# Attention steps at the exact compressed width, with two masked key copies

**Profiler page.** The page is one execution under the profiler, slowest core; times in us unless marked ns, Lnnn a source line. Parts: engine busy times, 40 slices in busy tenths (PEclk is TensorE's granted clock), DMA queues, the critical chain, the costliest instruction groups (busy, mean ns, idle before and its releaser), DMA issues.

```text
span 373.7 us, 12654 instructions
## 1 busy us (share of the span) xinstructions
PE 290.3 (78%) x4683; PEld 247.0 (66%) x4683; DVE 250.9 (67%) x730; ACT 204.1 (55%) x446; POOL 259.1 (69%) x403
## 2 busy tenths in 40 slices
PE   1778496899999999960599799687977978877570
PEld 0655375899999999960245688566766856665560
DVE  6885633333333333412988968999999999999951
ACT  2513536254444545431238867778876987887400
POOL 4277778666656566676679366799988988899720
PEclk9999989699999999995579969989897998999695
DMA  8999772269999999517100125600000000000000
GB/s 263 371 356 361 182 276 80 58 195 273 288 315 326 314 339 325 151 26 195 39 0 0 9 22 41 47 4 20 11 11 11 11 10 11 11 11 11 11 11 21
DMA packets 82331, 46.86 MB, mean 125 GB/s; under 512 B 38638, under 2 KB 80149, under 8 KB 82017
## 3 DMA queue, kind: packets, MB, share of 16 engines
q1 hardware_dynamic: 78912, 41.75, 40.0%
q0 software_dynamic: 3072, 4.25, 3.6%
q10 hardware_dynamic: 288, 0.10, 0.1%
HBM read 36.01 MB, written 10.58 MB: 125 GB/s over the span
## 4 chain that ended last, share of the span: by engine, by line
PE 30%; POOL 23%; DVE 15%; issue 15%; DMA 10%; SPq 2%; ACT 1%; POOLq 1%; DVEq 0%; ACTq 0%
PE psum L1225 28%; POOL rope L554 10%; DVE arena L1142 7%; POOL xs_rows L437 6%; DMA xs_rows<-arena 4%; DVE arena L1150 3%; POOL yt_rows L464 3%; DMA arena<-xs_rows 2%; DMA yt_rows<-arena 2%; POOL arena L554 2%; PE psum L1343 2%; DMA arena<-yt_rows 1%; POOL arena L568 1%; POOL arena L571 1%; SPq L403 1%
## 5 line engine op out<-in xcount | busy, mean ns | idle before, releaser
L1225 PE MATMUL psum<-arena 128*32 128x36 f32 (+9 forms) x3978 | 219.3, 250 | 22.6 <-DVE arena L1150 11.0
L1225 PEld LDWEIGHTS psum<-arena 128*32 128x32 f32 (+3 forms) x3978 | 195.9, 149 | 40.8 <-issue 17.5
L554 POOL TENSOR_TENSOR rope<-rope,arena 128x64 f32<-128x64 f32 x156 | 82.0, 556 | 13.1 <-DVE arena L1142 11.7
L464 POOL DMA_INDIRECT yt_rows<-arena x64 | 60.3, 942 | 37.0 <-issue 20.1
L948 DVE TENSOR_TENSOR arena<-arena,psum 128x224 f32<-128x224 f32 x64 | 24.9, 389 | 59.7 <-ACT arena L679 54.9
L1142 DVE TENSOR_REDUCE arena<-rope 128x4 f32<-128x64 f32 x156 | 47.4, 357 | 3.4 <-ACT rope L782 3.4
L679 ACT ACTIVATE arena<-psum 128x224 f32<-128x224 f32 x64 | 22.9, 357 | 48.2 <-PE psum L1225 45.3
L782 ACT ACTIVATE rope<-psum 128x512 f32<-128x512 f32 (+4 forms) x52 | 36.4, 701 | 20.7 <-DVE arena L1150 12.6
L437 POOL DMA_INDIRECT xs_rows<-arena x32 | 32.5, 1015 | 17.0 <-issue 9.1
L1150 DVE STREAM_TRANSPOSE arena<-rope 128x512 f32<-128x512 f32 (+4 forms) x52 | 43.2, 831 | 0.0
L788 ACT ACTIVATE rope<-rope 128x512 f32<-128x512 f32 (+4 forms) x52 | 38.0, 731 | 5.3 <-POOL rope L554 4.8
(11 more groups left out here) (164 smaller groups left out, 379.1 us busy)
## 6 DMA issues: line engine op xcount, KB each, us to landing
arena<-in_L_ffn_w_dram SPq DMA_DIRECT2D x64, 256.0 KB, 4.5
arena<-in_L_ffn_wo_dram SPq DMA_DIRECT2D x32, 256.0 KB, 5.4
xs_rows<-arena SPq DMA_DIRECT2D x1, 3640.0 KB, 14.5
arena<-xs_rows SPq DMA_DIRECT2D x16, 227.5 KB, 4.8
rope<-in_c_rope_dram SPq DMA_DIRECT2D x1, 2048.0 KB, 9.2
arena<-yt_rows SPq DMA_DIRECT2D x8, 256.0 KB, 4.5
x<-in_L_attn_x_dram SPq DMA_DIRECT2D x4, 256.0 KB, 4.3
yt_rows<-arena POOLq DMA_INDIRECT x64
```

Of the source, the lines that this page charges most:

```text
L464: pool.indirect_dma_start(yt[:, :], bass.IndirectOffsetOnAxis(ap=xg.bitcast(I32)[0:CAP, b, u % QB, D:D + 1], axis=0), ysb[0:CAP, u, :], No ...
L554: pool.tensor_tensor(sl[:, :, lo:hi], sl[:, :, lo:hi], mx[:, s % SR, b, :].unsqueeze(2).to_broadcast([P, HG, hi - lo]), ALU.subtract).then ...
L1225: return pe.matmul(out, lhsT, rhs, start=start, stop=stop, skip_group_check=True)
```

**Starting point.**

| | before |
|---|---|
| median of 3 runs | 377.1 us |
| profiled execution, its own time | 375.57 us |
| its span in the trace | 373.7 us |
| TensorE busy | 290.3 us (78%) |
| VectorE busy | 250.9 us (67%) |
| GpSimd busy | 259.1 us (69%) |
| ScalarE busy | 204.1 us (55%) |

**Computes.**

```python
# q, k after rotary embedding; nb = 128 compressed keys, one per 16 tokens
sc = einsum('bhsd,bhnd->bhsn', q4, ck4) * SCALE
comp_mask = (arange(nb) + 1) * 16 <= arange(s)[:, None]
a_comp = masked_softmax(sc, comp_mask)            # compressed keys
top_idx = top_k(sc.mean(axis=(1, 2)), 2)          # 2 blocks, 8 keys of each
a_sel = masked_softmax(ss, causal_sel & valid)    # 16 selected keys
wmask = (cols <= rows) & (cols > rows - 32)
a_win = masked_softmax(sw, wmask)                 # window of 32 keys
out = g0 * (a_comp @ cv) + g1 * (a_sel @ vs) + g2 * (a_win @ v)
return out @ Wo + bo
```

**Change tried.** The window columns come first in a slot, then the 16 selected ones, then exactly the 2s+1 compressed columns that step s can see. Every head group of a slot has a fixed stride of 224 columns. Columns past the width are zeroed once per slot by GpSimd, before the steps begin, and the turning, which still goes by blocks of 32, reads these zeros. The mask of window and selected keys is one table for each step, loaded as a constant (1,281 KB in place of 408 KB) and filled in place by VectorE for the selected keys; a last column is masked by a product two columns wide. The masked keys come in two copies, by the parity of the block of 32 partitions, in place of four.

```diff
+def branches_at(s):
+    w = WIN + SELN
+    return (WIN, w), (w, w + 2 * s + 1), (0, WIN)
...
-        pt = carve([P, TR, HG * (NKB + 2), 32])
+        pt = carve([P, TR, HG, NKB + 2, 32])
...
+            pool.wait_ge(rope_rd, 4 * NG)
+            for r in range(SR):
+                pool.memset(sc[r][:, :, MV + 2 * r + 1:], 0.0).then_inc(pads_set, 1)
...
             def subtract(s):
-                w = comp_width(s // SPT)
                 pool.wait_ge(mx_set, 3 * (s + 1))
-                sl = sc[s % SR][:, 0:HG * (w + WIN)].rearrange("p (h c) -> p h c", h=HG)
-                for b, (lo, hi) in enumerate(((0, SELN), (SELN, w), (w, w + WIN))):
+                sl = sc[s % SR]
+                for b, (lo, hi) in enumerate(branches_at(s)):
...
-                for h in range(HG):
+                for h in range(2):
                     act.activation(kw[:, h, 32 + g * GW:32 + (g + 1) * GW], k2[:, g * GW:(g + 1) * GW], ACT.Copy,
                                    scale=hm[:, h:h + 1]).then_inc(kw_set, 1)
...
             def take_scores(s):
-                w = comp_width(s // SPT) + WIN
+                w = MV + 2 * s + 1
...
             def exponentials(s):
-                w = comp_width(s // SPT) + WIN
+                w = MV + 2 * s + 1
                 act.wait_ge(sub_set, 3 * (s + 1))
-                act.activation(sc[s % SR][:, 0:HG * w], sc[s % SR][:, 0:HG * w], ACT.Exp, scale=SCALE).then_inc(p_set, 1)
+                act.activation(sc[s % SR][:, :, 0:w], sc[s % SR][:, :, 0:w], ACT.Exp, scale=SCALE).then_inc(p_set, 1)
...
             def turn_probs(s):
-                nb = HG * (comp_width(s // SPT) // 32 + 2)
+                nb = comp_width(s // SPT) // 32 + 2
                 dve.wait_ge(p_set, s + 1)
+                dve.wait_ge(pads_set, 2 + min(s + 1, SR))
...
-                dve.transpose(pt[:, s % TR, 0:nb, :],
-                              sc[s % SR][:, 0:nb * 32].rearrange("p (a b) -> p a b", b=32)).then_inc(pt_set, 1)
+                dve.transpose(pt[:, s % TR, :, 0:nb, :],
+                              sc[s % SR][:, :, 0:nb * 32].rearrange("p h (a b) -> p h a b", b=32)).then_inc(pt_set, 1)
...
             def scores(s):
-                w = comp_width(s // SPT)
+                w = SELN + 2 * s + 1
...
-                    mm(o[:, :, 0:SELN], bfc[r, 0, :], selm[r, s, :].unsqueeze(1).to_broadcast([64, 2, SELN]), stop=False)
+                    mm(o[:, :, 0:MV], bfc[r, 0, :], steps_mask[r, s, :].unsqueeze(1).to_broadcast([64, 2, MV]), stop=False)
-                    mm(o[:, :, w - 32:w + WIN], bfc[r, 0, :], mrow[r].unsqueeze(1).to_broadcast([64, 2, MV]), start=False, stop=False)
+                    mm(o[:, :, WIN + w - 1:WIN + w], bfc[r, 0, :], edge[r].unsqueeze(1).to_broadcast([64, 2, 1]), start=False, stop=False)
-                    mm(o[:, :, 0:w], lhs[r], kc4[r, h:h + 2, 0:w], start=False, stop=False)
+                    mm(o[:, :, WIN:WIN + w], lhs[r], kc2[r, :, 0:w], start=False, stop=False)
-                    ins = mm(o[:, :, w:w + WIN], lhs[r], kw[r, h:h + 2, s * SUB:s * SUB + WIN], start=False)
+                    ins = mm(o[:, :, 0:WIN], lhs[r], kw[r, :, s * SUB:s * SUB + WIN], start=False)
```

More of the change, by code:

```diff
@@ L66 @@
 V_BANK = (5, 3, 5, 5)
-MV = 32 + WIN
-ARENA = 38900
+MV = WIN + SELN
+SCW = KCW + WIN
+ARENA = 34900
 C_ID, C_BM, C_RS, C_HM, C_E, C_THR, C_TRI, C_QP, C_TOK, C_Q4, C_J, C_CV = [
-    sum((128, 4, 2, 4, 64, MAX_ROUNDS - 1, 128, 64, 16, 4, 8)[:i]) for i in range(12)]
+    sum((128, 4, 2, 2, 64, MAX_ROUNDS - 1, 128, 64, 16, 4, 8)[:i]) for i in range(12)]
 C_ONE = C_CV + 4 * P
@@ L139, in recurrent_two_layers @@
         bfc = sb("bfc", [P, 3, P], BF16)
-        mask = sb("mask", [P, 17, MV], BF16)
+        mask = sb("mask", [P, NSUB * MV + 2], BF16)
         rounds_i = sb("rounds_i", [P, 1], I32)
@@ L218, in recurrent_two_layers @@
         k2 = carve([P, S])
-        kw = carve([P, HG, 32 + S])
+        kw = carve([P, 2, 32 + S])
         kc = carve([P, KCW])
-        kc4 = carve([P, HG, KCW])
+        kc2 = carve([P, 2, KCW])
         cv = carve([P, NKB, HG, 2, 4, VR])
-        scw = HG * (KCW + WIN)
+        scw = HG * SCW
         in_rope = 2 * S // scw
@@ L228, in recurrent_two_layers @@
         sc += [sc_more[:, r, :] for r in range(SR - in_rope)]
+        sc = [slot.rearrange("p (h c) -> p h c", h=HG) for slot in sc]
         q4 = carve([P, 2, SPT, 4, SUB])
         mx = carve([P, SR, 3, HG])
-        selm = carve([P, NSUB, SELN], BF16)
+        steps_mask = mask[:, 0:NSUB * MV].rearrange("p (s c) -> p s c", c=MV)
+        edge = mask[:, NSUB * MV:NSUB * MV + 1]
         gates = carve([P, NT, 3])
@@ L253, in recurrent_two_layers @@
         rs = cst[:, C_RS:C_RS + 2]
-        hm = cst[:, C_HM:C_HM + 4]
+        hm = cst[:, C_HM:C_HM + 2]
         iota_e = cst[:, C_E:C_E + E]
@@ L303, in recurrent_two_layers @@
         xsel_set, imp_mm, pos_set, pos_mm = sem("xsel_set"), sem("imp_mm"), sem("pos_set"), sem("pos_mm")
-        kc4_set, selk_set, cv_mm, cv_set, selm_set = (sem("kc4_set"), sem("selk_set"), sem("cv_mm"), sem("cv_set"),
+        kc2_set, selk_set, cv_mm, cv_set, selm_set = (sem("kc2_set"), sem("selk_set"), sem("cv_mm"), sem("cv_set"),
                                                       sem("selm_set"))
@@ L381, in _ @@
             sp.dma_start(rope[:, :, :], c_rope.rearrange("a p s -> p a s")).then_inc(rope_in, 16)
-            sp.dma_start(mask.rearrange("p a b -> p (a b)"), c_mask.bitcast(BF16)).then_inc(mask_in, 16)
+            sp.dma_start(mask[:, :], c_mask.bitcast(BF16)).then_inc(mask_in, 16)
             sp.wait_ge(scattered, 16 * 2 * NT)
@@ L513, in _ @@
             pool.memset(kw[:, :, 0:32], 0.0).then_inc(pads_set, 1)
-            pool.memset(kc4[:, :, SELN + NBLK:], 0.0).then_inc(pads_set, 1)
             pool.memset(xsel[:, :, SELN:], 0.0).then_inc(pads_set, 1)
@@ L748, in _ @@
             act.wait_ge(kc_set, 2)
-            for h in range(HG):
-                act.activation(kc4[:, h, SELN:SELN + NBLK], kc[:, SELN:SELN + NBLK], ACT.Copy, scale=hm[:, h:h + 1]).then_inc(kc4_set, 1)
+            for h in range(2):
+                act.activation(kc2[:, h, SELN:SELN + NBLK], kc[:, SELN:SELN + NBLK], ACT.Copy, scale=hm[:, h:h + 1]).then_inc(kc2_set, 1)
             def spread_q(i, a):
@@ L781, in take_scores @@
                     act.wait_ge(pt_set, s - SR + 1)
-                act.activation(sc[s % SR][:, 0:HG * w].rearrange("p (h c) -> p h c", h=HG),
-                               scores_at(s)[:, :, 0:w], ACT.Copy).then_inc(sc_cp, 1)
+                act.activation(sc[s % SR][:, :, 0:w], scores_at(s)[:, :, 0:w], ACT.Copy).then_inc(sc_cp, 1)
             def exponentials(s):
-                w = comp_width(s // SPT) + WIN
+                w = MV + 2 * s + 1
                 act.wait_ge(sub_set, 3 * (s + 1))
-                act.activation(sc[s % SR][:, 0:HG * w], sc[s % SR][:, 0:HG * w], ACT.Exp, scale=SCALE).then_inc(p_set, 1)
+                act.activation(sc[s % SR][:, :, 0:w], sc[s % SR][:, :, 0:w], ACT.Exp, scale=SCALE).then_inc(p_set, 1)
             def turned_out(i):
@@ L1073, in selected_mask @@
                                        posb[:, 0:SELN].unsqueeze(1).to_broadcast([P, hi - lo, SELN]), ALU.is_ge))
-                dve.tensor_scalar(selm[:, lo:hi, :], selt[:, lo:hi, :], -1.0, -NEG, ALU.add, ALU.mult).then_inc(selm_set, 1)
+                dve.wait_ge(mask_in, 16)
+                dve.tensor_scalar(steps_mask[:, lo:hi, WIN:], selt[:, lo:hi, :], -1.0, -NEG, ALU.add, ALU.mult).then_inc(selm_set, 1)
             values_gates(0)
@@ L1089, in _ @@
             blocks = [dve.value_load(topi[0:1, i:i + 1], min_val=0, max_val=NBLK - 1) for i in range(2)]
-            dve.wait_ge(kw_set, NG * HG)
+            dve.wait_ge(kw_set, NG * 2)
             for i, blk in enumerate(blocks):
-                dve.tensor_copy(kc4[:, :, 8 * i:8 * i + 8], kw[:, :, bass.ds(blk * CB + 32, 8)]).then_inc(selk_set, 1)
+                dve.tensor_copy(kc2[:, :, 8 * i:8 * i + 8], kw[:, :, bass.ds(blk * CB + 32, 8)]).then_inc(selk_set, 1)
             dve.wait_ge(pos_mm, 1)
@@ L1472, in scores @@
                     pe.wait_ge(v2_cp, 4)
+                pe.wait_ge(mask_in, 16)
                 pe.wait_ge(selm_set, 1 if s < SPT else 2)
@@ L1476, in scores @@
                 lhs = q4[:, s // SPT % 2, s % SPT, :, :].rearrange("p a b -> p (a b)")
-                mrow = mask[:, 16 if s == 0 else s % 16, :]
-                both = [(slice(64 * a, 64 * a + 64), 2 * a, scores_at(s)[:, 2 * a:2 * a + 2, :]) for a in range(2)]
-                for r, h, o in both:
-                    mm(o[:, :, 0:SELN], bfc[r, 0, :], selm[r, s, :].unsqueeze(1).to_broadcast([64, 2, SELN]), stop=False)
-                for r, h, o in both:
-                    mm(o[:, :, w - 32:w + WIN], bfc[r, 0, :], mrow[r].unsqueeze(1).to_broadcast([64, 2, MV]), start=False, stop=False)
-                for r, h, o in both:
```

(35 more changed lines are left out.)

**Predicted.** The prediction took VectorE to bound the attention steps from step 8 on and TensorE's products to bound the start; savings of 4.0 + 0.7 = 4.7 us gave 372.4 us, range 369.6 to 375.4 us with 8 chances in 10.

**Effect.** Slower: a run takes 2.7% more time than it did.

The changed kernel took 387.19 us (median of 4 runs, 386.82 to 387.38) against 376.91 us before (375.43 to 377.38): a ratio of 1.027, 95% interval 1.023 to 1.030. It is slower by 10 us. The profiled execution took 387.07 us, its span is 385.3 us. On the chips of the experiments the kernel before scatters, 374.4 to 387.8 us, so the ratios given there compare only runs within 1.5% of the fastest of the same kernel.

A forecast was written before the change was run, and what follows sets the result against it.

The forecast's parts named there:

- VectorE bounds the steps from step 8 on: Attention steps from step 8: VectorE busy 43.48 us in each of two 44 us stretches, with three maxima and one turning per step.
- shorter maxima save 4.0 us there: Maximum over compressed columns, tiles 2 to 15: 3,840 fewer elements per partition take 4.0 us of work off VectorE's path.
- the forecast's price per element: VectorE's maximum: 1.03 ns an element, from 406 ns for 256 elements and 737 ns for 576.
- the strided turning keeps its duration: VectorE's turning in each step: same block count and same duration, 964 ns for 768 elements, though strided by head.
- The rival that made it dearer: Each of 64 turnings 0.12 us longer, VectorE gaining 7.7 us: about 380 us; slower by over 0.5% had chance 0.07.
- the start saves 0.7 us on TensorE: Starting steps, tiles 0 and 1: score products on average 32 columns narrower per step save some 0.7 us over eight steps.
- the zeroing is free: Before the steps: zeroing five slots fits into the 6.07 us in which GpSimd waits for the first maximum, costing nothing.
- the longer mask load is done in time: Mask table load ahead of the attention steps: finished long before it is needed, so no time was counted for it.

**Why the prediction was wrong.**

The main cause: TensorE pauses just ahead of the attention steps, while VectorE selects the blocks, and just behind that its clock falls to half (0.50 where 1.00 is full). In the kernel before it was back after some 7 us; after the change it stayed at half for 37 us (48 us in a second profile) of starting steps, in which TensorE then sets the pace. With six surplus products of 256 columns, five in the longer of two pauses and one ahead of step 1, the same changed kernel on the same chip went from 387.87 to 378.92 us, and the stretch from the first score product to the division of tile 0 from 35.91 to 25.16 us. Which of the six is needed was not tried.

- That VectorE bounds the steps from step 8 on, and that shorter maxima save 4.0 us there: the mechanism held, and the size too. The maxima of all 64 steps took 58.3 us before and 54.4 us after, 3.9 us less. From the division of tile 0 to that of tile 12 the time fell from 103.26 to 99.89 us, by 3.37 us; at the forecast's price per element tiles 2 to 12 hold 3.1 us of the 4.0. Behind tile 12, where the rest was due, nothing was gained (0.32 us more). With the surplus products in both kernels the time between these divisions fell from 103.35 to 99.54 us, by 3.81 us.
- That the strided turning keeps its duration: right, 965 against 964 ns for 768 elements. The rival that made it dearer did not come about.
- That the start saves 0.7 us on TensorE because its products are narrower: this is the step that failed. The price per column, 1.64 ns, was read at full clock and carried over to the kernel after, so what the clock would do had no term in the sum. Eight such products took 0.65 us just ahead of the fall of the clock and 1.13 us just behind it, in the kernel before already. The start, from the first score product to the division of tile 0, grew from 27.26 to 35.76 us, by 8.5 us, as most of it ran at half clock. With the clock held up by the surplus products the term has its sign back: 26.54 us for the kernel before, 25.18 us for the changed one, 1.36 us less.
- That the zeroing is free because GpSimd idles there: the second step that failed. GpSimd did have the time, but its five zeroings held a two-element cast of VectorE for 1.96 us, 0.16 us before, on the chain that everything waits for. In the kernel before, five zeroings of 512 elements and nothing else raised the time to 387.14 us, ratio 1.023 (1.015 to 1.031), with the cast at 1.77 us and half clock up to some 247 us. With the zeroings moved into the steps the changed kernel had its short cast, but the time was still 384.59 us: the low clock stayed. Once surplus products had taken the low clock away from the start, the changed kernel took 375.68 us with its zeroings in one block (six products) and 372.60 us with the zeroings in the steps (four products) on one chip; the ranges, 373.79 to 384.61 and 369.97 to 375.61 us, overlap.
- That the longer mask load is done in time: right. It was issued at 44.0 us and landed 14.2 us later, and its table is first needed at 219.5 us. With the load moved behind the experts the changed kernel took 386.14 us, a ratio of 1.021 in place of 1.027.
- The 3.3 us by which the experts ended later in the profile were not in the forecast and have no settled cause. With the same early load the experts ended between 169.25 and 173.23 us, in the kernel before and its variants, with the short load, between 169.91 and 171.95 us.

The clock in the rows goes from 1.00 to 0.50 after TensorE waited 1.28 and 1.92 us in the kernel after, and also after 1.34 and 0.63 us in the kernel before; with the surplus products it stayed at 1.00 there, though a wait of 1.28 us was left. The Trainium skill says on its page "TensorE: Matmul & The Clock Gate", under "What's actually happening": "the default state is throttled, and activity releases the throttle". The surplus products agree with it, 1.00 where 0.50 stood; the starting steps of the kernel after do not, as TensorE was busy there for 8.00 us of 8.00 over several stretches and yet stayed at 0.50.

What decides how soon it comes back is only partly settled. Counted from the first score product, in single profiles, it came back after 9 us in the kernel before, after 28 and 31 us with products as wide as before and the cast held, and after 38 to 48 us with narrow products, cast held or not. So the early return was missing with either the held cast or the narrower products. Which trait of them does it was not shown. It was not shown either whether the kernel before loses it at times by itself: no trace of its runs of 384 us and more exists, but their mean granted clock, 0.870 to 0.892, is like that of the four runs with the zeroing alone, 0.875 to 0.884.

A gain of about the size of the prediction, 4.7 us, appears once both disturbances are gone. The changed kernel with the surplus products and with the zeroings in its steps took 372.60 us (4 runs, 369.97 to 375.61) where the kernel before took 378.91 us, a ratio of 0.986 (0.977 to 0.996), which leaves some 2 to 9 us.

**What to carry to other kernels.**

A saving on the engine that sets the pace can be lost ahead of the loop. Look for pauses of TensorE in front of a stretch that it bounds, read the granted clock on both sides, and price that stretch at either clock before counting on a term of it. Work put into an engine's idle time is free only if it holds up no other engine's critical instruction: here a block of GpSimd zeroings ran beside a cast of VectorE on the chain, and behind the first subtractions it would have been out of the way. If a short pause can't be removed, a few surplus products in it may be cheaper than the clock that it costs: six of them brought 9 us in the changed kernel, while four in the kernel before, whose clock came back early, brought nothing (ratio 0.998, 0.992 to 1.005).

**What was not expected of the hardware.**

A cast of two elements waited for the end of a whole series of zeroings: it was taken up at 215.09 us, 0.6 us after the first of five began, and ended at 217.05 us with the last. The Trainium skill's page "SBUF — State Buffer", under "SBUF: two separate sides", says that one pair of ports, which GpSimd shares with VectorE's instructions in a 2-port performance mode and some with two inputs, is "an exclusive lock", that whoever starts first has it "for the whole instruction" and that "the other fully blocks". The blocking agrees, if the cast ran in such a mode, which no view shows; its length does not stop at one instruction here, since each zeroing takes about 0.55 us and the cast was held for 1.8 us, to the end of the fifth. With the five zeroings alone on the kernel before it was the same: the cast ended at 215.52 us, the last zeroing at 215.51 us. The measurement decides: these zeroings back to back held the cast as one block. Not every VectorE instruction waited: the index search that ran beside the first zeroing took 0.28 us, as in the kernel before.

TensorE's clock stayed at 0.50 for more than 30 us while its products filled every stretch (8.00 us of 8.00). With the score products as wide as before in the changed kernel the clock returned 31 us after the first of them in place of 38 us, and the time was 382.72 us, though TensorE had more to compute.
